# A transformer block on eight cores: tile 0's projection ahead of tile 1's q,k,v, small work divided anew, an ending by chunk

**Profiler page.** The page is one execution under the profiler, slowest core; times in us unless marked ns, Lnnn a source line. Parts: engine busy times, 40 slices in busy tenths (PEclk is TensorE's granted clock), DMA queues, the critical chain, the costliest instruction groups (busy, mean ns, idle before and its releaser), DMA issues.

```text
span 137.7 us, 2419 instructions; the slowest of 8 cores (137.0 to 137.7 us)
## 1 busy us (share of the span) xinstructions
PE 129.8 (94%) x918; PEld 113.9 (83%) x918; DVE 82.7 (60%) x203; ACT 69.5 (51%) x123; POOL 18.7 (14%) x29
## 2 busy tenths in 40 slices
PE   6999999999899999999999999999999999999920
PEld 6877776778788999888889998999889998999920
DVE  2025278898966968752955435679554544545491
ACT  4034598989946445639364543353534444353100
POOL 7000035949200000000000000022000000000040
PEclk9999999999999999999999999999999999999998
DMA  5899999500899800180001378951300000000004
GB/s 93 206 297 310 315 335 331 199 5 10 170 134 294 312 8 0 19 290 0 0 0 38 121 271 279 307 217 48 112 0 0 0 0 0 5 2 0 0 0 152
DMA packets 6363, 16.80 MB, mean 122 GB/s; under 512 B 816, under 2 KB 1840, under 8 KB 6352
## 3 DMA queue, kind: packets, MB, share of 16 engines
q1 hardware_dynamic: 6352, 16.65, 40.4%
HBM read 15.53 MB, written 1.11 MB: 121 GB/s over the span
## 4 chain that ended last, share of the span: by engine, by line
PE 84%; DVE 9%; ACT 2%; issue 1%; POOL 1%; DVEq 0%; POOLq 0%
PE up_ps L749 30%; PE acc L767 19%; PE m L767 17%; PE up_ps L560 4%; PE up_ps L566 2%; DVE ln_stats L904 2%; DVE x_tok L925 1%; PE m L712 1%; DVE up_lo L887 1%; PE m L579 1%; DVE pre_ln L1018 1%; POOL ln_rstd L357 1%; PE m L621 1%; ACT x1t_hi L441 1%; DVE out_tok L925 1%
## 5 line engine op out<-in xcount | busy, mean ns | idle before, releaser
L1027 DVE TENSOR_TENSOR h_lo<-h_gelu,h_hi 128x512 fp32r<-128x512 f32 x36 | 24.7, 689 | 19.5 <-ACT h_hi L473 19.3
L473 ACT ACTIVATE h_hi<-h_gelu 128x512 fp32r<-128x512 f32 x36 | 22.7, 630 | 24.6 <-DVE h_gelu L1036 16.6
L462 ACT ACTIVATE h_gelu<-up_ps 128x512 f32<-128x512 f32 x36 | 21.2, 593 | 21.0 <-PE up_ps L749 20.1
L1036 DVE TENSOR_TENSOR h_gelu<-h_gelu,gates 128x512 f32<-128x512 f32 x32 | 22.0, 689 | 14.5 <-ACT h_gelu L462 13.5
L749 PE MATMUL up_ps<-x1t_hi,up_hi 128*128 128x512 f32 x72 | 28.7, 399 | 0.0
L749 PE MATMUL up_ps<-x1t_hi,up_lo 128*128 128x512 f32 x72 | 28.4, 395 | 0.0
L749 PE MATMUL up_ps<-x1t_lo,up_hi 128*128 128x512 f32 x72 | 22.4, 392 | 0.0
L357 POOL TENSOR_TENSOR ln_rstd<-ln_var_eps,mhalf 128x2 f32<-128x2 f32 (+2 forms) x8 | 6.2, 792 | 111.8 <-DVE ln_var_eps L914 111.8
L767 PE MATMUL acc<-dn_hi,h_hi 128*128 128x256 f32 x72 | 20.4, 283 | 0.5 <-DVE x_tok L925 0.5
L767 PE MATMUL m<-dn_hi,h_lo 128*128 128x256 f32 x72 | 20.4, 283 | 0.0
L767 PE MATMUL m<-dn_lo,h_hi 128*128 128x256 f32 x72 | 20.4, 283 | 0.0
(11 more groups left out here) (164 smaller groups left out, 159.8 us busy)
## 6 DMA issues: line engine op xcount, KB each, us to landing
gates<-gate_dram SPq DMA_DIRECT2D x16, 512.0 KB, 9.2
gates<-up_t SPq DMA_DIRECT2D x5, 384.0 KB, 12.4
gates<-down_t SPq DMA_DIRECT2D x5, 384.0 KB, 13.0
x_t<-xt SPq DMA_DIRECT2D x4, 256.0 KB, 6.5
x_tok<-xt_prefix SPq DMA_DIRECT2D x2, 512.0 KB, 6.7
out<-out_tok SPq DMA_DIRECT2D x3, 256.0 KB, 2.6
h_gelu<-up_t SPq DMA_DIRECT2D x1, 384.0 KB, 8.9
h_gelu<-down_t SPq DMA_DIRECT2D x1, 384.0 KB, 9.4
```

Of the source, the lines that this page charges most:

```text
L462: act.activation(h_gelu[:, (NE * t + u) % NHG, :], up_ps[u % NUP][:, :], ACT.Gelu).then_inc(gelu_done, 1)
L473: act.activation(h_hi[:, u % RING, :], h_gelu[:, g % NHG, :], ACT.Copy).then_inc(hi_done, 1)
L1027: dve.tensor_tensor(h_lo[:, u % RING, :], h_gelu[:, (NE * t + u) % NHG, :], h_hi[:, u % RING, :].bitcast(F32), ALU.subtract).then_inc(lo_d ...
L1036: dve.tensor_tensor(held, held, gates[:, r, :], ALU.mult)\
```

**Timings so far.**

- median of 3 runs: 139.5 us (139.14 to 142.8)
- the profiled execution: 139.39 us, span 137.7 us on its slowest core
- cores' spans: 137.0 to 137.7 us
- TensorE busy: 129.8 us (94%)
- VectorE / ScalarE / GpSimd busy: 82.7 / 69.5 / 18.7 us
- TensorE's waits found by the trace: 1.1 us at the start, 0.3 us for `lg_t`, 0.5 us for `x_tok` ahead of `down(0, 0)`
- chain that ended last: PE 84%, DVE 9%, ACT 2%

**Task.**

```python
def attn(ids, qkv_w, qkv_b, proj_w, proj_b):          # ids 4 x 2048 x 256, one head of 16
    q, k, v = jnp.split(ids @ qkv_w.T + qkv_b, 3, axis=-1)
    wei = jnp.where(tril, jnp.einsum('btd,bsd->bts', q, k), 0.0)      # no softmax
    out = jnp.tile(jnp.einsum('bts,bsd->btd', wei, v), (1, 1, 16))
    return out @ proj_w.T + proj_b

def ffn(x, ...):                                       # 2 shared and 16 routed experts of 128
    shared = einsum(gelu(einsum('th,seh->tse', xt, shared_up)), shared_down)
    probs = softmax(xt @ router_w.T)                   # top 4 of 16 are kept as gates
    routed = einsum(gelu(einsum('th,reh->tre', xt, routed_up)) * gate, routed_down)
    return shared + routed

x = layernorm(x + attn(x))
x = layernorm(x + ffn(x))
```

**Modification.** Tile 0's projection is issued before tile 1's q,k,v, and all its residual transposes behind `front_across(0)`. Tile 1's k,v bias pass goes from ScalarE to VectorE, as does half of its q pass; VectorE makes one of tile 0's two high halves; the first weight split of GpSimd is in three parts around the reciprocal roots, and the low part (1, 0) goes from VectorE to GpSimd. Tile 1's residual transposes move from `opening` to places among the front's steps; `front_scores(1)`, `front_within(1)`, `front_across(1)` and `front_proj(1)` move later. At the end the sums of tile 1 lie in four banks and are closed chunk by chunk, and ScalarE normalises two of the four chunks.

```diff
 PAIRS = ((0, 2), (2, 4))
-ENDING = ((0, 2), (2, 3), (3, 4))
+ENDING = ((0, 1), (1, 2), (2, 3), (3, 4))
+LAST_BY_ACT = (0, 1)
+CLOSING = ((0, 3), (3, 4))
-BY_POOL = ((0, 0), (0, 1), (1, 1), (2, 0), (2, 1))
-sums = [[...], [(m0, 0), (m0, 1), (m1, 0), (m2, 0)]]
+BY_POOL = ((0, 0), (0, 1), (1, 0), (1, 1), (2, 0), (2, 1))
+sums = [[...], [(m0, 0), (acc[0], 0), (m1, 0), (m2, 0)]]
...
 # gpsimd
+for u in range(2):
+    split_unit(u)                      # a third of split_low(0, 0) each
 for a, b in PAIRS:
     rstd(ln1, 0, a, b)
-for c, k in BY_POOL[:3]:
+split_unit(2)
+for c, k in BY_POOL[1:4]:
     split_low(c, k)
 pool.wait_ge(gate_done, 1)
...
 # scalar
 front_o(0)
 split(0, 0)
-front_q(1)
-front_kv(1)
+front_q(1, (0,))
 centre(0)
...
-front_x1(0)
+front_x1(0)                            # the first half only
 split(0, 1)
-front_o(1)
 split(1, 0)
 split(1, 1)
 front_lgt(0)
+front_o(1)
...
 high(NT - 1, NE - 1)
+act.wait_ge(neg2_done, 1)
+for c in LAST_BY_ACT:
+    act.activation(out_tok[:, c, :], total(c), ACT.Identity, bias=neg_mean[:, c:c + 1]).then_inc(centred2, 1)
+act.wait_ge(ln2.rstd_done, NCH + CLOSING[0][1])
+for c in LAST_BY_ACT:
+    act.activation(out_tok[:, c, :], out_tok[:, c, :], ACT.Copy, scale=ln2.rstd[:, c:c + 1]).then_inc(out_by_act, 1)
...
 # tensor: the front
 proj_stack()
-residual(0, (0, 1))
 front_across(0)
-residual(0, (2, 3))
+residual(0, range(NCH))
+front_proj(0)
 front_qkv(1)
-front_proj(0)
-keep(6, up_ps[1])
+keep(8, up_ps[1])
+front_x1t(0, (0, 1))
 front_tok(1)                           # now waits for q_done too
-front_scores(1)
-front_x1t(0, (0, 1))
+residual(1, (0, 1))
 front_ds(1)
 front_x1t(0, (2, 3))
-front_within(1)
-front_across(1)
+residual(1, (2,))
+front_scores(1)
 opening()
...
 # tensor: opening
 up_part(0, 0, 0)
 lgt_part(0, 0)
 lgt_part(0, 1).then_inc(lgt_ps, 1)
-residual(1, range(NCH))
+front_within(1)
+front_across(1)
+up_part(0, 0, 1).then_inc(up_done, 1)
 front_logits(0)
+up(0, 1)
+residual(1, (3,))
 front_proj(1)
-up_part(0, 0, 1).then_inc(up_done, 1)
-up(0, 1)
 up(0, 2)
 front_gatet(0)
...
 # tensor: down of tile 1, expert 0
+down_chunks(t, u, range(1))
+pe.wait_ge(summed, 2)
+mm = down_chunks(t, u, range(1, NCH))
...
 # tensor: the ending
-for u in range(NE - LAG, NE - 1):
-    last_down(u, *ENDING[0])
-last_down(NE - LAG, *ENDING[1])
-last_down(NE - 1, *ENDING[0]).then_inc(acc_done, 1)
-...
+for c in range(2):
+    for u in range(NE - LAG, NE - 1):
+        last_down(u, c, c + 1)
+for c in range(2):
+    last_down(NE - 1, c, c + 1).then_inc(acc_done, 1)
+for c in range(2, NCH):
+    for u in range(NE - LAG, NE):
+        mm = last_down(u, c, c + 1)
+    mm.then_inc(acc_done, 1)
...
 # vector: the front
 front_o(0)
+dve.tensor_tensor(rt_st[:, :, QD:QD + NRT], ...)       # from behind front_state(1)
 for i in range(2):
     front_moments(0, i)
     negate_means(i)
-front_tok(1)
+front_kv(1)
+front_q()                              # block 1 of tile 1's q
 dve.wait_ge(ln1.rstd_done, NCH)
 dve.tensor_scalar(x1_tok[:, 0, 2, :], ...)
+front_tok(1)
+front_x1hi()                           # the second half of x1t_hi
+front_x1lo(0, (0,))
+front_state(1)
+front_x1lo(0, (1,))
 front_mask(1)
-front_state(1)
-front_x1lo(0)
 front_o(1)
-split_low(1, 0)
 router_shift(0)
 dve.wait_ge(proj_ps, 2)
 stats(ln1, 0, 1, lambda c: projected(1, c))
 router_gate(0)
...
 # vector: the ending
+for c in range(2):
+    closing_add(c)                     # wait for acc_done, back_add of one chunk
+    back_stats(q, c, c + 1)
+closing_add(2)
+moments(ln2, q, *PAIRS[0])
+back_stats(q, 2, 3)
+dve.tensor_scalar(neg_mean[:, a:b], ...).then_inc(neg2_done, 1)
+moments(ln2, q, 2, 3)
+var_eps(ln2, q, *CLOSING[0])
+closing_add(3)
+back_stats(q, 3, 4)
+moments(ln2, q, 3, 4)
+var_eps(ln2, q, *CLOSING[1])
 dve.wait_ge(out_dma, 16 * len(PAIRS))
-for a, b in ENDING:
+for a, b in ENDING[len(LAST_BY_ACT):]:
     normalise(ln2, q, a, b, total, out_tok)
```

More of the change, by code:

```diff
@@ L158, in build @@
         neg_done, centred, x1_by_act = sem("neg_done"), sem("centred"), sem("x1_by_act")
+        neg2_done, centred2, out_by_act = sem("neg2_done"), sem("centred2"), sem("out_by_act")
         rt_hi_done, rt_split = sem("rt_hi_done"), sem("rt_split")
@@ L174, in build @@
         gatet_done, lgt_done, x1hi_done = sem("gatet_done"), sem("lgt_done"), sem("x1hi_done")
+        x1hi_by_dve = sem("x1hi_by_dve")
         gated, lo_done = sem("gated"), sem("lo_done")
@@ L211, in wait, with parts @@
                 eng.wait_ge(s, count)
+        def parts(c, k):
+            return WCH if (c, k) == BY_POOL[0] else 1
         def staged(c, k):
@@ L248, in build @@
         X1_DVE = NCH - len(BY_ACT)
-        BY_POOL = ((0, 0), (0, 1), (1, 1), (2, 0), (2, 1))
-        sums = [[(acc[0], 0), (acc[0], 1), (acc[1], 0), (acc[1], 1)], [(m0, 0), (m0, 1), (m1, 0), (m2, 0)]]
+        BY_POOL = ((0, 0), (0, 1), (1, 0), (1, 1), (2, 0), (2, 1))
+        sums = [[(acc[0], 0), (acc[0], 1), (acc[1], 0), (acc[1], 1)], [(m0, 0), (acc[0], 0), (m1, 0), (m2, 0)]]
         def summed_up(t, c):
@@ L256, in summed_up, with x1hi_ready @@
             return two_halves(ps)[:, place, :]
+        def x1hi_ready(eng, t, h):
+            if t > 0:
+                eng.wait_ge(x1hi_done, h + 2)
+            else:
+                eng.wait_ge((x1hi_done, x1hi_by_dve)[h], 1)
         block = ctx.enter_context(nc.Block())
@@ L315, in _ @@
                 spread_gates(p)
[L317 to L321, removed]
+            for a, b in PAIRS:
+                sp.wait_ge(ln2.done, b)
+                sp.dma_start(out_v[0][:, a:b, :], out_tok[:, a:b, :]).then_inc(out_dma, 16)
+            n = len(LAST_BY_ACT)
+            sp.wait_ge(out_by_act, n)
+            sp.dma_start(out_v[NT - 1][:, 0:n, :], out_tok[:, 0:n, :]).then_inc(out_dma, 16)
+            for a, b in ENDING[n:]:
+                sp.wait_ge(ln2.done, NCH + b - n)
+                sp.dma_start(out_v[NT - 1][:, a:b, :], out_tok[:, a:b, :]).then_inc(out_dma, 16)
+            sp.wait_ge(out_dma, 16 * (len(PAIRS) + 1 + len(ENDING) - n))
         @block.gpsimd
@@ L358, in rstd, with split_unit @@
                     .then_inc(ln.rstd_done, b - a)
+            def split_unit(u):
+                pool.wait_ge(chunk_hi_done, 1)
+                pool.tensor_tensor(up_lo[:, u].rearrange("p k e -> p (k e)"), staged(0, 0)[:, u * C:(u + 1) * C],
+                                   up_hi[:, u].rearrange("p k e -> p (k e)").bitcast(F32), ALU.subtract)\
+                    .then_inc(w_split[0][0], 1)
+            for u in range(2):
+                split_unit(u)
             for a, b in PAIRS:
                 rstd(ln1, 0, a, b)
-            for c, k in BY_POOL[:3]:
+            split_unit(2)
+            for c, k in BY_POOL[1:4]:
                 split_low(c, k)
             pool.wait_ge(gate_done, 1)
-            split_low(*BY_POOL[3])
+            split_low(*BY_POOL[4])
             rstd(ln1, 1, 0, NCH)
-            split_low(*BY_POOL[4])
+            split_low(*BY_POOL[5])
             for a, b in PAIRS:
                 rstd(ln2, 0, a, b)
-            for a, b in ENDING:
+            for a, b in CLOSING:
                 rstd(ln2, NT - 1, a, b)
@@ L378, in split, with front_q @@
                 act.activation(chunk(c, up_hi, dn_hi)[k], staged(c, k), ACT.Copy).then_inc(chunk_hi_done, 1)
-            def front_q(p):
+            def front_q(p, blocks=range(NB)):
                 act.wait_ge(qkv_ps, p + 1)
-                for g in range(NB):
+                for g in blocks:
                     rows = slice(g * BLOCK + KV, g * BLOCK + QKV)
@@ L386, in front_q @@
                                    bias=b_kvq[rows, :]).then_inc(q_done, 1)
[L388 to L393, removed]
             def front_tok(p):
@@ L437, in front_x1 @@
             def front_x1(p):
-                for h, ps in enumerate(x1t_banks[p]):
+                for h, ps in enumerate(x1t_banks[p][:1 if p == 0 else KH]):
                     act.wait_ge(x1t_ps, KH * p + h + 1)
@@ L526, in _ @@
             for k in range(2):
-                act.wait_ge(w_split[IN_GELU][k], 1)
+                act.wait_ge(w_split[IN_GELU][k], parts(IN_GELU, k))
             gelu(0, 0)
@@ L553, in _ @@
             high(NT - 1, NE - 1)
+            act.wait_ge(neg2_done, 1)
+            act.wait_ge(out_dma, 16 * len(PAIRS))
+            for c in LAST_BY_ACT:
+                act.activation(out_tok[:, c, :], total(c), ACT.Identity, bias=neg_mean[:, c:c + 1]).then_inc(centred2, 1)
+            act.wait_ge(ln2.rstd_done, NCH + CLOSING[0][1])
+            for c in LAST_BY_ACT:
+                act.wait_ge(centred2, c + 1)
+                act.activation(out_tok[:, c, :], out_tok[:, c, :], ACT.Copy, scale=ln2.rstd[:, c:c + 1]).then_inc(out_by_act, 1)
         @block.tensor
@@ L600, in front_tok @@
                 pe.wait_ge(kv_done, NB * (p + 1))
+                if p > 0:
+                    pe.wait_ge(q_done, NB * (p + 1))
                 for c in range(NCH):
@@ L746, in up_part @@
```

(55 more changed lines are left out.)

**Estimate beforehand.** The prediction took TensorE to bound the kernel, with no waits once down(0, 0) starts. From 139.5 us, 1.9 us for its later start less 0.3 us for the ending gave 141.1 us, range 139.0 to 142.2 us.

**Effect.** Run time went up by 1.9%.

| | before | after |
|---|---|---|
| median | 139.56 us (139.14 to 142.8, 4 runs) | 142.19 us (142.13 to 142.3, 4 runs) |
| profiled execution | 139.39 us | 142.21 us |
| cores' spans | 137.0 to 137.7 us | 140.0 to 140.5 us |
| TensorE / VectorE busy | 129.8 / 82.7 us | 130.8 / 82.6 us |

The ratio is 1.019, with a 95% interval of 1.0164 to 1.0216: the change made the kernel 2.6 us slower, and whether that is more than 2% stays open.

What follows compares the result with a forecast made beforehand.

Steps and rivals of the forecast that it cites:

- the delay of down(0, 0): Front: the first down matmul, waiting for tile 1's normalised tokens, was to start about 1.9 us later.
- the ending: After TensorE's unchanged stream: fewer VectorE normalisations with ScalarE's help, last chunk's addition queued behind chunk 2's moments; 0.3 us gained.
- Down(0, 0) sets the time, and everything behind it is a fixed stream of matmuls: Whole kernel: the time is the start of down(0, 0), 35.49 us before, plus fixed matmuls plus the ending.
- The 1.0 us that tile 0's projection gains is lost before the first up matmul, and the scores make it late: Front: last transposes at 21.9 to 22.4 us, no sooner; scores of about 1.0 us follow; first up matmul at 23.5 us, not 22.84.
- Tile 1's chain to down(0, 0) begins at the end of its projection: Front: statistics, router, other statistics, reciprocal root and four normalisations follow the projection; before, down(0, 0) came 9.0 us after its start.
- From the first up matmul to the late projection it takes 5.0 us: Front, TensorE: seven pieces sum to 5.0 us, so tile 1's projection starts at 28.4 us, 1.9 us later than 26.45.
- The gates wait too, since the router stands behind the projection on VectorE: Front, VectorE: router_gate(0) stands behind tile 1's later projection, so the gates wait as well; no separate size given.

**Why the prediction was right in its main mechanism and short in its size.**

The forecast was 141.1 us and 142.19 us were measured. The steps that failed are two terms of the sum: the delay of down(0, 0), put at 1.9 us, is 2.81 us, and the ending, put at 0.3 us gained, gives nothing.

**The main cause.** The kernel is bound by TensorE from down(0, 0), the first down matmul, to the end, and the change starts down(0, 0) 2.81 us later. This is counted in both traces from the transposes of `proj_stack()`, the common event of what follows, up to which TensorE has done the same work. About 1.8 us of it comes from where tile 1's attention projection stands in TensorE's stream: it was moved behind the rest of the first up and all of the second. Its results go to VectorE, which in program order waits for them before it computes the router's gates, and only then does the other statistics and the normalisation that down(0, 0) waits for. With that one move made in the kernel before, down(0, 0) came 1.83 us later and TensorE got the same two waits as in the kernel after, 1.2 us for the gates and 0.7 us for the tokens. With the projection moved forward again in the kernel after, down(0, 0) came 1.71 us sooner. With only the router put ahead of the wait, it came 1.61 us sooner, and the kernel took 140.82 us instead of 142.19. With both edits it came 1.84 us sooner, and the kernel took 140.75 us: the two act on one wait.

**The second cause** is the other 1.0 us: the first up matmul comes 1.00 us later, although tile 0's projection, the start of its own chain, comes 1.00 us sooner. With both edits, 0.97 us were left at down(0, 0), as much as this. By the traces, two steps share it. The last transposes of tile 0's tokens end 8.55 us after the common event instead of 8.10. Between tile 0's projection and them TensorE now has tile 1's q,k,v (1.0 us), eight fillers instead of six (0.5 us more), two residual chunks (0.6 us) and a wait of 0.5 us for q's bias pass, which VectorE does behind tile 0's statistics (it ends at 20.11 us); only the scores (1.0 us) have left this stretch. And from the last transposes to the first up matmul it is 1.23 us instead of 0.68: the scores, 1.08 us in the chain, and a residual chunk (0.22 us) stand between, where before it was `front_within` and `front_across`. The first high half that this matmul reads was ready at 22.81 us, 0.7 us ahead of it. This split is read from the traces; neither step was put back alone. With the bias passes all back on ScalarE, the first up matmul came another 0.97 us later, so VectorE's are the better choice in this order.

Point by point:

- *Down(0, 0) sets the time, and everything behind it is a fixed stream of matmuls.* Right: 96.00 us to the last matmul before, 96.19 after.
- *The 1.0 us that tile 0's projection gains is lost before the first up matmul, and the scores make it late.* Right in direction. The forecast was 23.5 us against 22.84, and the trace has 23.51, but this hit is luck: on that core the common event itself came 0.33 us sooner (13.73 us for 14.06), through early matmuls that the change does not touch. From the common event it is 1.00 us late and not 0.66.
- *Tile 1's chain to down(0, 0) begins at the end of its projection.* True after, not quite before. The chain before ran over VectorE, which still had the weight split (1, 0) and the first steps of the router ahead of its statistics (start us, us, what):

```profile
24.84 1.80 DVE up_lo L887
26.64 0.22 DVE m L981
...
26.89 0.23 DVE lmax L983
...
27.15 0.22 DVE shifted L985
27.37 0.34 DVE ln_stats L904
```

  So the first 0.2 us of a later projection cost nothing: moved alone in the kernel before, it started 2.04 us later and down(0, 0) 1.83 us.
- *From the first up matmul to the late projection it takes 5.0 us.* Here the sum failed: it took 5.63 us (23.51 to 29.14). Each piece was taken at its steady rate. The chain has 1.12 us for the four matmuls of the first up (0.9 in the sum), 0.67 us for the two of its rest (0.5) and 1.59 us for the whole second up (1.4).
- *The gates wait too, since the router stands behind the projection on VectorE.* Right; it is the 1.2 us wait, and what putting the router first takes away.
- *Down(0, 0) moves by 1.9 us.* It moved by 2.81. The projection came 3.02 us later and not 1.9: 0.34 us more is the first up matmul, 0.63 us the interval behind it, and 0.15 us a slip, since 23.5 + 5.0 makes 28.5 us and not 28.4, which is 2.05 us after 26.45. From the projection to down(0, 0) it was then 8.83 us instead of 9.04, the 0.2 us named above.
- *The ending gives back 0.3 us.* Wrong: nothing. From the last matmul's start to the end of the last normalisation it is 3.21 us instead of 3.42, but TensorE's stream before it is 0.19 us longer. The timeline after shows where (start us, us, engine, line, operation):

```profile
130.56 0.69 DVE L1081 TENSOR_TENSOR h_lo<-h_gelu,h_hi 128x512 fp32r<-128x512 f32 x1 [0.70 <-ACT h_hi L496]
...
131.09 0.28 PE L804 MATMUL acc<-dn_hi,h_lo 128*128 128x256 f32 x1
131.31 0.39 PE L804 MATMUL m<-dn_hi,h_hi 128*128 128x256 f32 x1
131.53 0.28 PE L804 MATMUL m<-dn_lo,h_hi 128*128 128x256 f32 x1
```

The other down matmuls start 0.12 us apart; these stand 0.22 us apart, twice. The second of the three is the first matmul of the last expert, and VectorE's low half, for which it waits in the program, has just ended (130.56 + 0.69 = 131.25 us). Before, three matmuls of chunk 2 stood ahead of it, and there is no such gap. With the new ending alone the kernel before kept its time (139.58 us, ratio 1.000), with the same two gaps in TensorE's stream, which was 96.16 us long.

The sum was 141.1 us. With the measured 2.8 us for the front and nothing for the ending it would have been 142.3, against 142.19 us measured.

**What to carry to other kernels.**

Before a producer is moved later in a busy engine's stream, look at the consumer's stream too: on an engine that works in program order, everything behind its wait moves along, also what does not need that producer. Here putting the router ahead of the wait, one line moved, was worth 1.4 us, without a single matmul moved. And a head start (tile 0's projection 1.0 us sooner) is only worth what the following steps let through: follow it, in the trace, to the instruction that bounds the kernel.

The Trainium skill's page "TensorE: Matmul & The Clock Gate" says in "Step-by-step: what each phase is for" that only weight loads are pulled ahead, while "The MATMULs themselves stay in program order". The trace agrees: TensorE stood 1.2 us ahead of the gates' transposes, with the matmuls of the next up, which need nothing of the gates, behind them.

**What was not expected.**

- An up group can cost more right behind short matmuls. In the chain of the kernel after, the six matmuls of an up take 1.39 us in the steady stream and 1.59 us behind the transposes of the logits (64x64):

```profile
61.23 0.39 PE m L767 x4
61.62 1.59 PE up_ps L786 x6
...
64.63 1.39 PE up_ps L786 x6
...
73.09 0.44 PE m L773 x4
73.52 1.39 PE up_ps L786 x6
```

  The same 1.59 us stands behind the logits' transposes at 27.40 us, and the four matmuls behind the scores and the two behind `front_across` came out 0.2 us longer as well (1.12 us and 0.67 us). But it is not so behind every short work: behind the gates' transposes (128x128, L773) the group took 1.39 us. What tells them apart was not tried. The profile models the ends of matmuls, so the sum of such a stretch is surer than its parts.
- With the projection moved forward and the router ahead of the wait, down(0, 0) had no wait and was still 1 us late. The 8 filler matmuls (2.14 us in the timeline of the kernel after, from 17.04 us) look like the place to win that back. By the trace they are not: behind them and tile 0's first transposes TensorE ran out of work and waited 0.5 us for q's bias pass, and the scores, which read q and k, could not have started before that pass ended at 20.11 us. Sooner bias passes or scores behind the first up matmul were not tried.
- The last chunk's statistics, aggregation and reciprocal root do not get shorter by giving two other chunks to ScalarE: in the kernel after the root of a single value per partition took 0.67 us on GpSimd, and that of three 0.85 us.
